# A relational graph layer on one core: stores in quarters, gather landings by groups, attention values made bucket by bucket

### Which function is being tuned?

```python
# 6250 nodes, 200000 edges, 16 relations, 128 features; each edge has src, dst, rel
h = maximum(layernorm(x), 0)
semb, oemb = h[src] @ tokeys.T, h[src] @ toqueries.T
dots = sum(semb * relations[rel] * oemb, axis=1) / 128
values = exp(dots)
fr = src + n * rel
values = values / segment_sum(values, fr)[fr]
output = segment_sum(values[:, None] * h[dst], fr)        # (16, 6250, 128)
weights = einsum('rb,bij->rij', comps, bases_w)
out = einsum('rij,rnj->ni', weights, output)
return x + relu(out)
```

### What does the change do?

Seven things change together. (1) The 1 MB store of a bucket's Z is cut into four, each issued as its 512 columns are ready. (2) Each gathered tile adds to the semaphore of its group of eight (`land`), GpSimd waits for the landing of an earlier group at the start of each group, and TensorE sums group by group as they land, the first tile and the tail last. (3) Keys, queries, their product and V leave the chunk stage, where TensorE, ScalarE and GpSimd made them, and are made in the gather stage, one bucket ahead, by VectorE, TensorE and ScalarE. (4) In the chunk stage ScalarE makes the next H between the second and third copy of Z, not after the fourth. (5) The count of equal neighbours (LOC) is made on one column per edge, from a dense copy `q1` made by ScalarE, not on pairs. (6) The first tile is split 68 rows to SyncE and 60 to ScalarE. (7) The transposes and products that build the table of counts (ROWI) go to another bank and run before the last records.

```diff
+        GROUP = 8
+        PACED = FLOOR - 1
+        FIRSTK = 1
+        group_tiles = [range(max(FIRSTK, GROUP * q), min(GROUP * (q + 1), PACED)) for q in range(4)]
...
+        SPLIT = 68
+        def eights(lo, hi):
+            return [(p, min(8, hi - p)) for p in range(lo, hi, 8)]
...
-                sp.wait_ge(s["z_sb"], i * 4 + 4)
                 zr = Z[bass.ds(i * (P * R) + skip * R, n * R), :].rearrange("(p r) i -> p (r i)", r=R)
-                sp.dma_start(zr, ZS[par][0:n, :]).then_inc(zst[par], 16)
+                for k in range(4):
+                    sp.wait_ge(s["z_sb"], i * 4 + k + 1)
+                    sp.dma_start(zr[:, k * 512:(k + 1) * 512], ZS[par][0:n, k * 512:(k + 1) * 512]).then_inc(zst[par], 16)
...
-            def key_query(i, par):
-
-                pool.wait_ge(s["so_sb"], i + 1)
-                if dyn(i) or i >= 2:
-                    pool.wait_ge(s["rec_mm"], i - 1)
-                g.tensor_tensor(PR[par][:], SO[:, 0:P], SO[:, P:2 * P], ALU.mult).then_inc(s["prod"], 1)
...
+                    def group_landed(b, q):
+                        pool.wait_ge(land[q], (b + 1) * 16 * len(group_tiles[q]))
+                        pool.sem_inc(s["pool_go"], 1)
+
                     def tile(k):
+                        if k < PACED and k == group_tiles[k // GROUP][0]:
+
+                            if k >= 2 * GROUP:
+                                group_landed(b, k // GROUP - 2)
+                            elif dyn(b) or b >= 1:
+                                group_landed(b - 1, k // GROUP + 2)
                         g.indirect_dma_start(Gbuf[par][:, k, :], None, Z, bass.IndirectOffsetOnAxis(IDX[par][:, k:k + 1], 0))\
-                            .then_inc(gat[par], 16)
+                            .then_inc(land[k // GROUP] if k < PACED else gat[par], 16)
 
                     def tail(k):
...
+            dve.wait_ge(s["dense"], 1)
+            v.memset(local[:, :, 0], 0.0).then_inc(s["loc"], 1)
+            v.tensor_tensor(local[:, :, 1:GW], q_group[:, :, 1:GW], q_group[:, :, 0:GW - 1], ALU.is_equal)\
                 .then_inc(s["loc"], 1)
...
+            def value_normalise(b):
+
+                if dyn(b) or b >= 1:
+                    dve.wait_ge(s["nth"], b)
+                v.tensor_scalar(H[:], X[:, bass.ds(b, 1), :].rearrange("p a i -> p (a i)"), rstd[:, bass.ds(b, 1)],
+                                shift[:, bass.ds(b, 1)], ALU.mult, ALU.add).then_inc(s["nh"], 1)
+
+            def value_relu(b):
+                dve.wait_ge(s["nth"], b + 1)
+                if dyn(b) or b >= 1:
+                    dve.wait_ge(s["nkq"], b)
+                v.tensor_scalar(HT[0][:], NHT, 0.0, None, ALU.max).then_inc(s["nht"], 1)
+
+            def value_product(b):
+                dve.wait_ge(s["nkq"], b + 1)
+                if dyn(b) or b >= 1:
+                    dve.wait_ge(s["npr"], b)
+                v.tensor_copy(SO[:, 0:P], NKQ[:, P:2 * P]).then_inc(s["nq"], 1)
+                dve.wait_ge(s["nq"], b + 1)
+                if dyn(b) or b >= 1:
+                    dve.wait_ge(s["nv"], b)
+                v.tensor_tensor(PR[0][:], NKQ[:, 0:P], SO[:, 0:P], ALU.mult).then_inc(s["npr"], 1)
...
+                        value_normalise(b + 1)
                         records(b + 1)
+                        value_relu(b + 1)
                     if dyn(b) or b < NB:
                         own_counts(b)
+                    if dyn(b) or b + 1 < NB:
+                        value_product(b + 1)
+                    if dyn(b) or b < NB:
                         weights(b, par)
                     if dyn(b) or b + 1 < NB:
...
+                if k == 0:
+                    a.activation(q1[:], whole, ACT.Copy).then_inc(s["dense"], 1)
...
-            def copy_so(i):
-                act.wait_ge(s["so_mm"], i + 1)
-                if dyn(i) or i >= 1:
-                    act.wait_ge(s["prod"], i)
-                a.copy(SO[:], bank[6][:, 0:2 * P]).then_inc(s["so_sb"], 1)
...
-                    a.activation(V[:, bass.ds(i, 1), :].rearrange("p a r -> p (a r)"), bank[3][:, 256:256 + R],
-                                 ACT.Exp, scale=1.0 / EMB).then_inc(s["v"], 1)
...
+                    copy_z(i, par, 0, 2)
                 if dyn(i) or i + 1 < NB:
                     normalise(i + 1)
+                if dyn(i) or i < NB:
+                    copy_z(i, par, 2, 4)
                 if dyn(i) or 2 <= i:
...
+            def value_exp(b):
+
+                act.wait_ge(s["nv"], b + 1)
+                a.activation(V[:, bass.ds(b, 1), :].rearrange("p a r -> p (a r)"), bank[2][:, P:P + R], ACT.Exp,
+                             scale=1.0 / EMB).then_inc(s["v"], 1)
...
-                t_.matmul(bank[6][:, 0:P], KQT[:, 0, :], HT[par][:], start=True, stop=True)
-                t_.matmul(bank[6][:, P:2 * P], KQT[:, 1, :], HT[par][:], start=True, stop=True)\
-                    .then_inc(s["so_mm"], 1)
...
-                    pe.wait_ge(s["prod"], i + 1)
-                    t_.matmul(bank[3][:, 256:256 + R], PR[par][:], relT[:], start=True, stop=True)
...
+            def value_turn(b, free):
+
+                pe.wait_ge(s["nh"], b + 1)
+                if dyn(b) or b >= 1:
+                    pe.wait_ge(s["v"], b)
+                if free is not None:
+                    pe.wait_ge(s["o"], free)
+                t_.transpose(NHT, H[:], identf[:]).then_inc(s["nth"], 1)
+
+            def value_keys(b):
+                pe.wait_ge(s["nht"], b + 1)
+                t_.matmul(NKQ[:, 0:P], KQT[:, 0, :], HT[0][:], start=True, stop=True)
+                t_.matmul(NKQ[:, P:2 * P], KQT[:, 1, :], HT[0][:], start=True, stop=True).then_inc(s["nkq"], 1)
+
+            def value_dots(b):
+                pe.wait_ge(s["npr"], b + 1)
+                t_.matmul(NV, PR[0][:], relT[:], start=True, stop=True).then_inc(s["nv"], 1)
+
             with pe.If(bad < 1):
...
+                    def add(k, start=False, stop=False):
+                        return t_.matmul(bank[2][:, 0:EMB], OW[:, k, :], Gbuf[par][:, k, :], start=start, stop=stop)
+
+                    for q in range(4):
+                        pe.wait_ge(land[q], (b + 1) * 16 * len(group_tiles[q]))
+                        for k in group_tiles[q]:
+                            add(k, start=(k == FIRSTK))
+                    pe.wait_ge(gat[par], g_total)
+                    pe.sem_inc(s["pe_go"], 1)
+                    pe.wait_ge(row[par], row_total)
+                    add(0)
+                    for k in range(PACED, G):
+                        mm = add(k, stop=(k == G - 1))
                     mm.then_inc(s["acc"], 1)
 
...
                         turn_records(b + 1, 1 - par, rl_total)
+                        value_turn(b + 1, b - 1 if dyn(b) or b >= 2 else None)
                     if dyn(b) or b < NB:
                         tables(b, par)
+                    if dyn(b) or b + 1 < NB:
+                        value_keys(b + 1)
+                    if dyn(b) or b < NB:
                         sum_counts(b)
+                    if dyn(b) or b + 1 < NB:
+                        value_dots(b + 1)
                     if dyn(b) or b >= 1:
                         aggregate(b - 1, 1 - par, row_total)
                     if dyn(b) or b < NB:
```

More of the change, by code:

```diff
@@ L133, in program @@
         BT = [sb(f"BT{p}", [EP, 2, NG, NBP], F16) for p in range(2)]
-        LOC2 = sb("LOC2", [EP, NCOL, 2], F16)
+        LOC = sb("LOC", [EP, NCOL], F16)
+        q1 = sb("q1", [EP, NCOL], F16)
         M = sb("M", [EP, TC, NBP], F16)
@@ L144, in program @@
         own8 = late[:, G // 2 * P + 2 * P:G // 2 * P + 2 * P + 16 * P].bitcast(F32).rearrange("p (t n) -> p t n", t=8)
-        same = [pay_all[0:EP, p, 0:2 * NCOL // GW * (GW - 1)] for p in range(2)]
+        same = [pay_all[0:EP, p, 0:NCOL // GW * (GW - 1)] for p in range(2)]
         DS = [sb(f"DS{p}", [WIN, 2 * NS], F16) for p in range(2)]
@@ L207, in program @@
         names = """const x_in0 x_in1 x_in2 x_in3 x_in4 w_in bases_in edges_in kq_t kq_sb wt_mm wt_sb comps_d edge edges_done
-            dup loc stat varr stdd ln ohb s8 s8_sb bt bt_sb ncount own fold half m_sum rk ohs idxw mx pos pay d_mm d_sb rec_mm rec_sb scat
-            h th ht so_mm so_sb prod z_mm z_sb zst0 zst1 zrow v ends ends_mm nt nt_mm nt_row join marks_sb marks_st
-            rl0 rl1 rl_t ri dec nlf idx inv rrf ohn ohr ord vr cnt cm cx cs masks x3 w w3 bd tp oht lk ow gat0 gat1 row0 row1 sp_go act_go first acc o ost0 ost1
+            dup dense loc stat varr stdd ln ohb s8 s8_sb bt bt_sb ncount own fold half m_sum rk ohs idxw mx pos pay d_mm d_sb rec_mm rec_sb scat
+            h th ht nh nth nht nkq nq npr nv z_mm z_sb zst0 zst1 zrow v ends ends_mm nt nt_mm nt_row join marks_sb marks_st
+            rl0 rl1 rl_t ri dec nlf idx inv rrf ohn ohr ord vr cnt cm cx cs masks x3 w w3 bd tp oht lk ow gat0 gat1 land0 land1 land2 land3 row0 row1 sp_go act_go first acc o ost0 ost1
             pool_go pe_go iota_p
@@ L217, in program @@
```

(139 more changed lines are left out.)

6 lines of the change are left out of this document (removed).

### What did one profiled run look like?

One profiled execution on the slowest core, in us unless ns is written; L12 is line 12 of the kernel. 1 busy time (PEld: TensorE's weight loads), 2 busy tenths in 40 slices (PEclk: granted clock), 3 DMA queues, 4 the chain that ended last, 5 costly groups with the idle time before them and its releaser, 6 DMA issues.

```text
span 2423.7 us, 50120 instructions
## 1 busy us (share of the span) xinstructions
PE 1345.0 (55%) x9112; PEld 994.2 (41%) x9113; DVE 1358.7 (56%) x2410; ACT 453.6 (19%) x868; POOL 1567.8 (65%) x1779
## 2 busy tenths in 40 slices
PE   2889898445554545464545445454546464554543
PEld 2656666323343434343433434343434343343433
DVE  7887878565454554545545454545454545555450
ACT  3555555211010110101010111101010101011110
POOL 3222222277777777777777777777777777777775
PEclk8999999766767666666766666666666676666666
DMA  4333333122222222222222222222222222222222
GB/s 127 143 126 142 130 138 135 69 57 57 60 56 59 56 59 58 57 58 57 59 58 58 59 57 59 57 59 57 58 57 58 57 58 58 58 59 57 59 56 43
DMA packets 89169, 172.24 MB, mean 71 GB/s; under 512 B 35284, under 2 KB 56908, under 8 KB 82487
## 3 DMA queue, kind: packets, MB, share of 16 engines
q0 software_dynamic: 51008, 102.90, 16.6%
q1 hardware_dynamic: 31282, 65.41, 7.4%
q10 hardware_dynamic: 6624, 1.76, 0.3%
HBM read 112.99 MB, written 57.82 MB: 70 GB/s over the span
## 4 chain that ended last, share of the span: by engine, by line
POOL 57%; issue 19%; POOLq 1%; ACTq 1%; PE 1%; DMA 0%; DVE 0%; ACT 0%; DVEq 0%
POOL arena L481 57%; PE bank L1274 1%; ACTq L1064 1%; POOLq L473 1%; ACTq L1060 0%; DMA arena<-Z_messages,IDX 0%; POOLq L485 0%; POOLq L497 0%; DMA arena<-Z_messages 0%; POOLq L474 0%; POOLq L478 0%; POOLq L71 0%; DVE OHR L722 0%; POOLq L476 0%; DVE IDX L737 0%
## 5 line engine op out<-in xcount | busy, mean ns | idle before, releaser
L481 POOL DMA_INDIRECT arena<-Z_messages,IDX x1544 | 1458.7, 945 | 479.7 <-issue 470.2
L1274 PE MATMUL bank<-arena 128*128 128x128 f32 x3528 | 515.7, 320 | 587.9 <-DMA arena<-Z_messages,IDX 560.5
L1274 PEld LDWEIGHTS bank<-arena 128*128 128x128 f32 x3528 | 507.7, 235 | 599.5 <-issue 573.7
L1046 ACT COPY pay_all<-bank 128x1024 bf16<-128x1024 bf16 x147 | 108.0, 807 | 1579.0 <-issue 1570.7
L794 DVE SCALAR_TENSOR_TENSOR O<-bank,X 128x128 f32<-128x128 f32 x49 | 14.3, 292 | 567.1 <-PE bank L1274 531.1
L786 DVE TENSOR_TENSOR arena<-stage,bank 128x512 f32<-128x512 bf16 x441 | 268.0, 680 | 0.2 <-PE bank L1261 0.2
L444 POOL DMA_INDIRECT bucket_streams<-REC,IDXW x50 | 52.1, 1043 | 310.6 <-ACT REC L981 296.7
L724 DVE TENSOR_TENSOR stage<-bank,NLF 128x4608 bf16<-128x4608 f32 x49 | 242.4, 4947 | 0.0
L1230 PE MATMUL bank<-stage,OHR 128*128 128x512 bf16 (+1 forms) x441 | 200.6, 623 | 34.7 <-DVE arena L786 30.9
L1261 PE MATMUL bank<-pay_all 128*128 128x256 bf16 x882 | 143.4, 293 | 137.7 <-DVE arena L786 131.4
L1160 PE MATMUL bank<-WT,HT 128*128 128x512 f32 x392 | 185.4, 612 | 0.0
(11 more groups left out here) (180 smaller groups left out, 1470.7 us busy)
## 6 DMA issues: line engine op xcount, KB each, us to landing
arena<-Z_messages SPq DMA_DIRECT2D x3136, 0.5 KB
arena<-Z_messages ACTq DMA_DIRECT2D x3136, 0.5 KB
Z_messages<-stage SPq DMA_DIRECT2D x48, 1024.0 KB, 3.9
arena<-Z_messages,IDX POOLq DMA_INDIRECT x1544
X<-in_x SPq DMA_DIRECT2D x4, 768.0 KB, 12.6
out<-O SPq DMA_DIRECT2D x48, 64.0 KB
arena<-in_L_gnn_bases_w SPq DMA_DIRECT2D x1, 1024.0 KB, 14.8
bucket_streams<-arena SPq DMA_DIRECT2D x1, 882.0 KB
```

The lines of the kernel that those rows point to most:

```text
L481: g.indirect_dma_start(Gbuf[par][:, k, :], None, Z, bass.IndirectOffsetOnAxis(IDX[par][:, k:k + 1], 0))\
L1046: a.copy(ORT[:, 8 * k:8 * k + n, :].rearrange("p k e -> p (k e)"), bank[TPB[k]][:, :].bitcast(BF16)[:, 0:n * P]).then_inc(s["oht"], 1)
L1274: mm = t_.matmul(bank[2][:, 0:EMB], OW[:, k, :], Gbuf[par][:, k, :], start=(k == 0), stop=(k == G - 1))
```

### How fast was the old version?

| | before |
|---|---|
| time, median of 3 | 2425.97 us |
| profiled execution: its time / its span | 2425.36 us / 2423.7 us |
| PE busy | 1345.0 us (55%) |
| DVE busy | 1358.7 us (56%) |
| ACT busy | 453.6 us (19%) |
| POOL busy | 1567.8 us (65%) |
| chain that ended last, by engine | POOL 57%, issue 19%, all others 1% or less |
| mean granted TensorE clock | 0.73 of full speed |

### Faster or slower?

Change in run time: -1.7%.

The changed kernel takes 2384.67 us (median of 8 runs, 2378.95 to 2385.18); the kernel before, run beside it, takes 2425.72 us. The ratio is 0.9827, with a 95% interval of 0.9817 to 0.9838: 41 us faster. The forecast was 2351 us with a range from 2333 to 2382, so the direction was right and the size was not: a gain of 1.7%, clear of the noise, but short of 2%, from which a change is called faster here.

The account below looks back on a forecast made before the run. GpSimd was taken to bound the gather stage, TensorE and VectorE the chunk step. Savings of 61, 3, 8 and 3 us sum to 75: 2426 - 75 = 2351 us, 8 times in 10 between 2333 and 2382.

Parts of the forecast that it names:

- GpSimd is the limit of the gather stage: Gather stage: 1,544 gathers of 945 ns, one every 1.25 us, keep it at about 1,930 us.
- The attention work vanishes in the gather stage: Gather stage: the few short operations per bucket moved there disappear in the 39 us of one bucket's gathers.
- The chunk stage: 61 us from steps of 6.8 us: Chunk stage: steps fall from 8.04 to 6.8 us, 1.24 us in some 49 steps, saving 61 us.
- an allowance for an imperfect fit: Chunk step: 6.8 us taken, though VectorE without its wait needs 6.5 and TensorE about as much.
- Quartered stores let the copies follow: Chunk stage: storing Z in quarters lets the copies of Z follow the shorter step; no separate size given.
- The small terms: Outside the chunk steps: perhaps 3 us from counting neighbours, 8 us at the end, perhaps 3 us from the scatter queue.
- Counting equal neighbours on half the elements: A stretch of VectorE whose first operation is 1.61 us: perhaps 3 us less.
- a shorter queue for the scatters: After the last chunk: a shorter scatter queue may give 3 us.
- The tail: 8 us less: Kernel end: summing by groups leaves about 2.8 us of matmuls after the last landing, not 10.8; 8 us less.
- The way to the other side: GpSimd, gather stage: 196 landing waits holding 0.6 us each cost 118 us, ending about 2469 us; slower given 0.06.

### Why was the prediction wrong?

**The main cause.** In the gather stage, the second of the kernel's two, GpSimd gathers a bucket's 31 to 35 tiles and the first tile of the bucket is loaded row by row by SyncE and ScalarE. The change hands four more rows of the first tile of each bucket to SyncE, 68 in place of 64. At 0.51 us a row this makes SyncE's turn 40.5 us a bucket, longer than the 39.4 us that the bucket's gathers take, and SyncE, not GpSimd, sets the pace of the gather stage. With only the split put back to 64, the changed kernel takes 2339.4 us, 45 us less; with only the split changed in the kernel before, that one goes from 2427.7 to 2474.4 us, 47 us more. The gain that was measured is 81 us from a gather stage that starts earlier, less 41 us lost in that stage and its tail (by the two traces, whose spans differ by 40 us).

**The step that failed.** The prediction said that GpSimd is the limit of the gather stage, and that the stage stays at about 1,930 us because the number of gathers and their cost stay. The cost did stay (945 ns), the stage did not: from first to last gather it took 1966.7 us in place of 1928.3. The forecast counted the limit's own work and never worked out the turn of the engines next to it. The change raised the load of one of them in plain sight, and the timeline of SyncE before the change had the numbers: 32.4 us for 64 rows, 6 to 8 us for the rest with its waits, in two turns read from it, and 43.7 us of waits for IDX in all, which is a slack of 0.9 us a bucket on average. Four rows cost 2 us.

**How far off.** The measured 2384.7 us is 2.7 us above the upper end of the range, and that nearness is luck: a loss of 41 us that no term had stood against gains before the first gather that were 14 us larger than forecast. With the split at 64 the kernel's 2339.4 us lies inside the range.

**The attention work vanishes in the gather stage.** The work that moved there was to disappear in the 39 us of a bucket's gathers. Right: with the split at 64 the gathers took 1929.9 us against 1928.3 before, with all of that work in the stage.

**The chunk stage: 61 us from steps of 6.8 us.** In this first stage, one bucket and one chunk a step, the forecast was that earlier H and the leaving of keys and queries take away VectorE's wait for its prefix. The mechanism was right, its size too small. The steps went from 8.03 to 6.43 us, 76.7 us in 48 steps. All of VectorE's 1.5 us of waiting vanished; an allowance for an imperfect fit was not needed. The prediction had given the parts like sizes, 0.83 us of waiting for H and 0.7 us of keys and queries. Measured, the place of H is worth 1.05 us a step in the kernel before (together with the quartered store) and 1.16 us in the changed one; the rest, mainly keys, queries and the relation product, 0.44 to 0.55 us. The larger part of the gain is a reordering of three lines. With H early and keys and queries kept, TensorE was busy for all of a 200 us stretch and VectorE for 190.0 us of it; without them both show 200.0 us, so what would shorten the step further is open.

**Quartered stores let the copies follow.** The forecast took the four smaller stores of Z as what lets its copies keep up. Not needed: with only the store put back in one piece in the changed kernel the step is 6.42 us.

**The small terms.** Counting equal neighbours on half the elements: from its first operation to the start of the statistics it is 9.2 us in place of 12.0, 2.8 us as against a forecast of 3; 2.2 us of it reach the first step. Between the last step and the first gather 2.3 us were saved, forecast 3 from a shorter queue for the scatters; what saved them was not taken apart.

**The tail: 8 us less.** The forecast was that sums by groups leave 2.8 us of matmuls behind the last landing in place of 10.8. Wrong in the changed kernel, where the tail grew from 19.5 to 22.1 us, and for the same cause: what comes last is no longer a gather. The end of its timeline:

```profile
2364.05 12.12 ACTq L1119 DMA_DIRECT2D arena<-Z_messages  x24
2365.01 3.36 PE L1347 MATMUL bank<-arena 128*128 128x128 f32 x14 [4.16 <-DMA arena<-Z_messages,IDX]
...
2377.16 2.93 PE L1347 MATMUL bank<-arena 128*128 128x128 f32 x12 [8.79 <-DMA arena<-Z_messages]
2380.12 0.29 DVE L834 SCALAR_TENSOR_TENSOR O<-bank,X 128x128 f32<-128x128 f32 x1 [27.24 <-PE bank L1347]
```

The sums by groups had stopped by 2368.4 us and then stood 8.8 us for the last rows of the first tile, which ScalarE was still issuing, from a late start: its turn hangs on tables that follow SyncE's records. With the split at 64 the tail was 13.3 us against 19.5 before, so the sums by groups are worth 6 us where GpSimd is the limit. There 26 matmuls in 5.93 us followed the last wait, in place of 72 in 10.80 us: the forecast's 2.8 us was less than half of what was left, since the last group, the tail and the first tile all come behind that wait, and the granted clock was 0.51 there against 0.75 before.

**The way to the other side.** The prediction feared the 196 waits for landings on GpSimd. They cost nothing: with the split put back no gap between two gathers was longer than 0.3 us; 112 gaps there were put down to a landing, and 27 in the changed kernel, of 0.30 us each.

### What carries over to other kernels?

Where one engine is the limit, write down the full turn of every engine beside it, its DMA issues too, which are not counted as busy: here SyncE, absent from the page's busy shares, was within 1 us a bucket of the limit. An engine's waits are its slack; before more work goes to it, divide them by the number of rounds. And an engine that works in order may hand out a short result early: moving one 0.49 us operation ahead of two copies gave 1.05 to 1.16 us in every step.

### What did the runs show of the hardware?

Issuing one row of 512 bytes from SyncE takes 0.51 us, the load of its row number included, whether 64 or 68 are issued in a bucket (32.38 / 64 and 34.92 / 68). The Trainium skill, DMA: Bandwidth & Descriptors, section Issuing engines are not separate DMA queues, says that starting DMAs from several engines saves only the time it takes to initiate them, which it calls usually small beside the DMA itself. For these rows the runs differ from the second half: the DMA of the last row took 1.2 us in the chain of waits of the changed kernel, the issue of one row 0.51 us, and since issues come one after the other, those of 68 rows fill 34.9 us of a 40.5 us turn.

SyncE's gap between the store of O and the fetch of RL is 0.9 us in one bucket and 3.7 us in the next (1320.91 to 1321.78, and 1359.92 to 1363.58), always in turn, in the four kernels whose SyncE timeline was read (before and after the change, and each with only the split changed). The loop holds two buckets, so the turn of the loop is the likely cause; that was not tested. It is 1.4 us a bucket on an engine that had less than 1 us to spare.

GpSimd's own operations grew longer in the chunk stage while VectorE had no pause: the scatter went from 1043 to 1403 ns in the mean, and the addition of counts took 1.59 us in place of 0.19 in every second step. With H made late again in the changed kernel, where VectorE was busy for 171.7 of 200 us, the scatter was back at 1020 ns. No run isolates the cause, and none shows that it cost time.
